# Batch 0's routing drain moved into batch 1's first pass, attention values kept in DRAM, last residual on VectorE

## The chip, the cores and the metric

One core of one Trainium2 chip runs the program. The metric is the device time of one execution in microseconds (us), taken as the median of several runs.

## What is computed

The input is two batches of 4096 tokens with 256 numbers each. A gated attention block comes first: layer norms, a projection to 64 query/key channels (four scaled and rotated heads of it), 512 values and 512 gates; inside groups of 64 tokens a squared-ReLU attention, and over the whole batch a linear attention through one 64 x 512 sum of key-value products. Its normalised output is added to `x`. Then a mixture of experts: 32 experts, 4 per token out of the best 4 of 8 groups, at most 1280 tokens per expert in the order of the tokens, and one shared expert for all tokens. The normalised sum is added again.

```python
qk, v, gate = silu(ln(x) @ Wqk + bqk), silu(ln(x) @ Wv + bv), silu(ln(x) @ Wg + bg)
attn    = relu(qq @ qk_.T / 64 + bias) ** 2           # in groups of 64
lin_kv  = einsum('bnd,bne->bde', lk, v) / n           # over the whole batch
out     = ln((gate * (attn @ v + lq @ lin_kv)) @ Wo + bo)
x       = x + ln(out)
x       = x + ln(experts(ln(x)) + shared(ln(x)))      # top 4 of 32, capacity 1280
```

Because `lin_kv` needs all tokens of a batch before any of its outputs, each batch is read in two passes.

## The kernel before

Each engine has its own instruction list, written out by hand, and semaphores order them. `attention` (L273) runs, for batch 0 and then batch 1, `pass_a` and `pass_b`, and after each of these four a meeting of all engines (`meet`, L264). The work goes in blocks of 512 tokens, 8 to a batch.

**First pass** (`pass_a`). For each block: VectorE takes statistics of the `x` rows (`x_stats`), POOL normalises them into `xn` (L499), TensorE transposes `xn` (L1402), ScalarE and VectorE split it into a high and a low half (`xh`, `xl`), which SP stores to DRAM. TensorE forms `u` (`queries`, L1418 to 1420), POOL multiplies it into four heads (L509, L514), VectorE rotates them (`rotate`, L1026 to 1032), TensorE transposes the heads (L1443), forms the values in three products of halves (L1407, L1390 to 1392) and adds up the key-value sum (L1426, L1427). The values `vt` of the whole batch stay in SBUF (L84), so do the attention weights `at` and the queries `lq`. VectorE's part of a step begins with `kb_low` (L1038).

**Second pass** (`pass_b`, with `blocks_b`, L294). It has 8 + 4 steps. In step `m`, block `m` is mixed (gates from `xh`, `xl`, reloaded from DRAM on POOL's queue into one buffer; then `kvd`, `kvl` and `vt`, L1541 to 1546) and multiplied by `wo` (L1578, L1580); block `m-1` is normalised (`stats` L1298, `norm` L840) and weighed by POOL (L549); block `m-2` gets its bias, its second norm and the residual (`add_x`, L1270, sum `x2`); block `m-3` its third norm into `rowb` and the store of `xf`; block `m-4` the routing: transposes (`turn_xf`, L1559), logits (L1567), `less_max`, `groups`, `experts`, `weights`, the count of hits (L1591 to 1594) and `slots`, which ends with `dsti` (L1235), semaphore `d_rec`; then POOL scatters 16 x 128 rows to their slots in DRAM (L481). TensorE's `turn_xf` of the next block waits for `d_rec` (L1556).

**The drain.** Steps 8 to 11 of a second pass have no mixing any more. TensorE is given chunks of the shared expert there (256 tokens each: `turn_e`, `up`, `down`, with `e_high`, `silu`, `h_high`, `e_low`, `product`, `h_low`):

```python
TAIL = ((4, 4, 4, 4), (3, 3, 3, 3))          # L282: chunks per drain step, batch 0 and batch 1
```

That is 16 chunks in batch 0's drain, 12 in batch 1's; the last 4 of 32 run after the attention, while the last scatter (L573), the filling of empty slots and the first expert's rows are under way. The shared weights are loaded and split at the start of each drain. Then come the 32 experts, 5 chunks each, their outputs added to `y_d` by POOL's indirect DMAs (L610).

**Last stage.** For each of 16 blocks of 512 tokens: SP loads `yt`, VectorE takes statistics (L1365), ScalarE the root (L909), VectorE `rs_c` and `nm_c` (L991, L993), ScalarE normalises (L912), POOL adds `x2r` into `yout` (L630), SP stores it.

## Time and profile before

| | us |
|---|---|
| median of 3 runs (lowest, highest) | 1950.69 (1944.63, 1953.76) |
| the profiled execution | 1959.0 |
| its span, first to last instruction | 1957.2 |
| TensorE busy, and mean granted clock | 1617.7, 0.889 |
| VectorE, ScalarE, POOL busy | 1082.8, 1003.1, 1019.9 |
| moved by DMA | 263.47 MB, 135 GB/s in the mean |

Times in rows are us from the start of the span. PE is TensorE, PEld its weight loads, DVE is VectorE, ACT is ScalarE, POOL is GpSimd, SP issues DMAs. The granted clock is a share of TensorE's higher level of 2.4 GHz; the lower one is 1.2 GHz. In the trace the first passes stand at about 39 to 207 and 556 to 725, the second passes with their mixing at 210 to 387 and 729 to 903, the drains behind them to 538 and 1047, the experts from 1094.6 to 1868.9, and the last stage behind that.

### The profile page before, as it was taken

The numbers are of one execution on the slowest core, as the hardware profiler recorded it, in microseconds if no ns is written. First come the engines' busy times: TensorE is split into PE (matmuls) and PEld (weight loads), VectorE is DVE, ScalarE is ACT, GpSimd is POOL, SyncE is SP. The second block draws the span as 40 slices with busy tenths as digits, with TensorE's granted clock in tenths as the row PEclk, the third lists the DMA queues.
The fourth block names the chain that finished last, engine by engine and source line by source line (L and its number), as shares of the span: only waits on it lengthen the run. The fifth ranks groups of instructions, "written<-read, shape, count | busy, mean of one in ns | idle before, by whom it ended". The sixth has DMA issues, their size and how long they took to land. (4 is left out here: it accounts for less than half of the span.)

```text
span 1957.2 us, 31230 instructions
## 1 busy us (share of the span) xinstructions
PE 1617.7 (83%) x11265; PEld 1509.3 (77%) x11265; DVE 1082.8 (55%) x3139; ACT 1003.1 (51%) x1824; POOL 1019.9 (52%) x779
## 2 busy tenths in 40 slices
PE   3788899868858889997566699999999999999900
PEld 2576788758847768877556699999999999999900
DVE  4767247655537762575544255555555555555556
ACT  2455356555435543565543255555555555555534
POOL 1433014845436321177446277776777777776644
PEclk7779999977858799997768799999999999999955
DMA  3221224555322221355322567677687767666555
GB/s 121 76 87 53 66 93 157 174 161 179 121 97 105 73 73 48 114 167 180 110 99 101 171 166 165 144 185 165 142 190 167 174 166 167 158 156 143 110 172 190
DMA packets 177481, 263.47 MB, mean 135 GB/s; under 512 B 38539, under 2 KB 124983, under 8 KB 175789
## 3 DMA queue, kind: packets, MB, share of 16 engines
q1 hardware_dynamic: 104736, 163.50, 25.9%
q0 software_dynamic: 67776, 90.72, 20.6%
q10 hardware_dynamic: 4816, 7.24, 1.3%
q8 instruction: 91, 1.49, 0.3%
q14 instruction: 62, 0.51, 0.1%
HBM read 137.13 MB, written 178.13 MB: 161 GB/s over the span
## 5 line engine op out<-in xcount | busy, mean ns | idle before, releaser
L610 POOL DMA_INDIRECT y_d<-eo,sx x320 | 501.8, 1568 | 242.5 <-ACT eo L870 129.8
L1390 PE MATMUL bank<-eh,wh 128*128 128x256 f32 x1536 | 459.2, 299 | 0.8 <-DVE el L1116 0.7
L1391 PE MATMUL bank<-el,wh 128*128 128x256 f32 x1536 | 442.3, 288 | 0.0
L1392 PE MATMUL bank<-eh,wl 128*128 128x256 f32 x1536 | 442.1, 288 | 0.0
L481 POOL DMA_INDIRECT xe_d<-row,dsti x256 | 263.6, 1030 | 155.7 <-issue 82.3
L1390 PEld LDWEIGHTS bank<-eh,wh 128*128 128x128 f32 x1536 | 303.7, 198 | 1.6 <-DVE el L1116 1.6
L1391 PEld LDWEIGHTS bank<-el,wh 128*128 128x128 f32 x1536 | 303.3, 197 | 0.0
L1392 PEld LDWEIGHTS bank<-eh,wl 128*128 128x128 f32 x1536 | 302.0, 197 | 0.0
L1121 DVE TENSOR_TENSOR hf<-bank,sa 128x512 f32<-128x512 f32 x192 | 132.4, 690 | 207.7 <-ACT sa L735 207.7
L735 ACT ACTIVATE sa<-bank 128x512 f32<-128x512 f32 x192 | 114.6, 597 | 235.9 <-PE bank L1392 235.8
L1390 PE MATMUL bank<-wh,hh 128*128 128x256 f32 x768 | 218.3, 284 | 6.8 <-DVE hl L1126 6.8
L1391 PE MATMUL bank<-wl,hh 128*128 128x256 f32 x768 | 217.9, 284 | 0.0
L1392 PE MATMUL bank<-wh,hl 128*128 128x256 f32 x768 | 217.8, 284 | 0.0
L740 ACT ACTIVATE hh<-hf 128x512 fp32r<-128x512 f32 x192 | 121.3, 632 | 177.9 <-DVE hf L1121 177.9
L1126 DVE TENSOR_TENSOR hl<-hf,hh 128x512 fp32r<-128x512 f32 x192 | 133.0, 693 | 133.9 <-ACT hh L740 133.9
L1116 DVE TENSOR_TENSOR el<-bank,eh 128x512 fp32r<-128x512 f32 x192 | 132.2, 688 | 121.0 <-ACT eh L730 121.0
L1390 PEld LDWEIGHTS bank<-wh,hh 128*128 128x128 f32 x768 | 147.9, 193 | 7.5 <-DVE hl L1126 7.5
L1391 PEld LDWEIGHTS bank<-wl,hh 128*128 128x128 f32 x768 | 148.0, 193 | 0.0
L1392 PEld LDWEIGHTS bank<-wh,hl 128*128 128x128 f32 x768 | 148.0, 193 | 0.0
L730 ACT ACTIVATE eh<-bank 128x512 fp32r<-128x512 f32 x192 | 114.2, 595 | 37.4 <-PE bank L1479 37.4
L870 ACT ACTIVATE eo<-bank,sx 128x256 f32<-128x256 f32 x320 | 131.6, 462 | 1.8 <-PE bank L1392 1.8
L499 POOL TENSOR_SCALAR xn<-xa,rs_a,nm_a 128x256 f32<-128x256 f32 x64 | 40.7, 646 | 157.9 <-DVE nm_a L993 157.8
(227 smaller groups left out, 3322.5 us busy)
## 6 DMA issues: line engine op xcount, KB each, us to landing
xg<-xe_d SPq DMA_DIRECT2D x160, 289.0 KB, 3.1
wld<-in_w SPq DMA_DIRECT2D x96, 256.0 KB, 4.7
xa<-in_x SPq DMA_DIRECT2D x16, 512.0 KB, 4.7
xh_d<-xh SPq DMA_DIRECT2D x16, 512.0 KB, 2.6
xl_d<-xl SPq DMA_DIRECT2D x16, 512.0 KB, 3.3
xh<-xh_d POOLq DMA_DIRECT2D x16, 512.0 KB
xl<-xl_d POOLq DMA_DIRECT2D x16, 512.0 KB
xb<-in_x SPq DMA_DIRECT2D x16, 512.0 KB, 5.3
```

Of the source, the lines that this page charges most:

```text
L481: pool.indirect_dma_start(xe_d, bass.IndirectOffsetOnAxis(ap=dsti[q][:, j:j + 1], axis=0), rowb[q][:, j // TOPK, :], None, bounds_check=NS ...
L610: pool.indirect_dma_start(y_d, bass.IndirectOffsetOnAxis(ap=sx[buf][:, t, 0:1], axis=0), eo[buf][:, t, :], None, bounds_check=NT - 1, oob_ ...
L730: nc.scalar.activation(eh[q][:, :, :], bank[bk][:, :].rearrange("p (k n) -> p k n", k=KD), ACT.Copy) \
L735: nc.scalar.activation(sa[q][:, :, :], bank[bk][:, :].rearrange("p (k n) -> p k n", k=KD), ACT.Silu) \
L740: nc.scalar.activation(hh[q][:, :, :], hf[q][:, :, :], ACT.Copy).then_inc(a_hh, 1)
L870: ins = nc.scalar.activation(eo[buf][:, t, :], bank[6 + c % 2][:, t * D:(t + 1) * D], ACT.Copy, scale=sx[buf][:, t, 1:2].bitcast(F32))
L1116: nc.vector.tensor_tensor(el[q][:, :, :], bank[bk][:, :].rearrange("p (k n) -> p k n", k=KD), eh[q][:, :, :].bitcast(F32), ALU.subtract).t ...
L1121: nc.vector.tensor_tensor(hf[q][:, :, :], bank[bk][:, :].rearrange("p (k n) -> p k n", k=KD), sa[q][:, :, :], ALU.mult).then_inc(d_hf, 1)
L1126: nc.vector.tensor_tensor(hl[q][:, :, :], hf[q][:, :, :], hh[q][:, :, :].bitcast(F32), ALU.subtract) \
L1390: nc.tensor.matmul(dst_, ah, bh, start=start, stop=False, **kw)
L1391: nc.tensor.matmul(dst_, ah, bl, start=False, stop=False, **kw)
L1392: return nc.tensor.matmul(dst_, al, bh, start=False, stop=stop, **kw)
```

## The change

The order of the stages becomes the following. A step of `step_both` holds a first-pass step of batch 1 and a drain step of batch 0.

```diff
-            for b in range(NBATCH):
-                pass_a(b)
-                meet(eng, name, b * 2 + 2)
-                pass_b(b)
-                meet(eng, name, b * 2 + 3)
+            first_a(0)
+            for m in range(NB):
+                step_a(m, m)
+            last_a(0)
+            meet(eng, name, 2)
+            first_b(0)
+            for m in range(NB):
+                step_b(m, m, stages(m))
+            for m in range(LAG):
+                step_both(NB + m, m, stages(NB + m))
+            for m in range(LAG, NB):
+                step_a(NB + m, m)
+            last_a(1)
+            meet(eng, name, 3)
+            first_b(1)
+            for m in range(NB):
+                step_b(NB + m, m, stages(m))
+            for m in range(NB, NB + LAG):
+                step_tail(NB + m, m, stages(m), list(range(sum(TAIL[:m - NB]), sum(TAIL[:m - NB + 1]))))
+            last_b()
+            meet(eng, name, 4)
...
-        TAIL = ((4, 4, 4, 4), (3, 3, 3, 3))
-        NTAIL = tuple(sum(t) for t in TAIL)
+        TAIL = (7, 7, 7, 7)
+        NTAIL = sum(TAIL)
```

All 28 chunks of the shared expert that ran in drains now run in batch 1's drain, 7 to a step, and the shared weights are loaded and split once. Steps 5 to 7 of batch 0's second pass also begin batch 1: load, statistics, normalising of blocks 8 and 9, `turn_x`, `queries`, `heads` and `rotate` of block 8, statistics of block 10. The instruction lists of a woven step, first VectorE's, then TensorE's:

```diff
+            def step_both(g, m, on):
+                routing = Own(dve, o_rt, (g - 4) * 10)
+                kb_low(g)
+                q_low(g)
+                if on[2]:
+                    add_bias(g - 2)
+                x_low(g + 1, 5)
+                q_and_k(g)
+                if on[2]:
+                    stats_2(g - 2)
+                if on[3]:
+                    stats_3(g - 3)
+                if on[1]:
+                    stats_1(g - 1)
+                v_low(g, 0)
+                v_low(g, 1)
+                x_stats(g + 3)
+                less_max(g - 4, routing, 2, TB * QK)
+                groups(g - 4, routing)
+                v_low(g, 2)
+                v_low(g, 3)
+                if on[3]:
+                    scales(0, g)
+                rotate(g + 1)
+                experts(routing)
+                scores(g)
+                x_scale(g + 3)
+                weights(g - 4)
+                if on[2]:
+                    add_x(g - 2, on[3])
+                slots(g - 4, 2, TB * QK + TB * E)
```

```diff
+            def step_both(g, m, on):
+                if m == 0:
+                    pe.wait_ge(a_yo, NB * 2)
+                    pe.wait_ge(d_lg, NB - 4)
+                turn_x(g + 1, 5)
+                if m > 0:
+                    pe.wait_ge(a_v, g * TB)
+                turn_xf(g - 4, 0)
+                if m > 0:
+                    add_kv(g - 1, 2)
+                    add_kv(g - 1, 3)
+                turn_heads(g, m)
+                pe.wait_ge(a_u, g + 1)
+                if m > 0:
+                    pe.wait_ge(d_rec, g - 4)
+                queries(g + 1)
+                pe.wait_ge(a_xft, (g - 4) * KD + KD)
+                project_all(g, m, range(0, TB // 2))
+                pe.wait_ge(a_u, g + 2)
+                logits(g - 4, 2, TB * QK)
+                project_all(g, m, range(TB // 2, TB))
+                score_products(g)
...
+                first_kv(g, m)
+                count(g - 4, 2, TB * QK + TB * E)
```

ScalarE's woven step is `x_out`, `turn`, `keys`, `x_high`, `silu_u`, four `values`, `expo`, `roots`, `sqrt_x`, then (behind VectorE's `scales`) `norm_3`, `norm_2`, `norm_1`. POOL's is `normalise`, `heads`, `weigh_rows` and, from the second step on, half a block's scatter, so that the scatters of blocks 4 to 7 reach into the plain first-pass steps and the second pass of batch 1. A step of the drain that is left, first VectorE's list, then TensorE's:

```diff
+            def step_tail(g, m, on, sh):
+                routing = Own(dve, o_rt, (g - 4) * 10)
+                if on[2]:
+                    add_bias(g - 2)
+                    stats_2(g - 2)
+                if on[3]:
+                    stats_3(g - 3)
+                if on[1]:
+                    stats_1(g - 1)
+                if m == NB:
+                    split_w(0, 0)
+                    e_low(0, 0, 0)
+                shared(sh[0])
+                if on[3]:
+                    scales(1, g)
+                shared(sh[1])
+                shared(sh[2])
+                less_max(g - 4, routing, 6, 0)
+                groups(g - 4, routing)
+                shared(sh[3])
+                experts(routing)
+                weights(g - 4)
+                if on[2]:
+                    add_x(g - 2, on[3])
+                shared(sh[4])
+                shared(sh[5])
+                slots(g - 4, 7, 0)
+                if g - 4 == NBLK - 1:
+                    empties()
+                for n in sh[6:]:
+                    shared(n)
```

```diff
+            def step_tail(g, m, on, sh):
+                if m == NB:
+                    turn_e(0, 0, xs[0], lambda: shared_in(0))
+                shared(sh[0])
+                shared(sh[1])
+                pe.wait_ge(d_lg, g - 4)
+                pe.wait_ge(d_rec, g - 4)
+                turn_xf(g - 4, 6)
+                shared(sh[2])
+                logits(g - 4, 6, 0)
+                for n in sh[3:6]:
+                    shared(n)
+                count(g - 4, 7, 0)
+                for n in sh[6:]:
+                    shared(n)
```

The values: `vt` shrinks from 8 blocks to two buffers of one block. Each first-pass step stores its block (1 MB) to `vt_d`; each second-pass step loads the next one on SP's queue. `xh` and `xl` now have two buffers in the second pass too, and `rowb` has four instead of three.

```diff
-        vt = sb("vt", [P, NB * TB, H], F32, cA)
+        vt = [sb(f"vt{i}", [P, TB, H], F32, c1) for i in range(2)]
...
+            def store_v(g):
+                sp.wait_ge(a_v, g * TB + TB)
+                sp.dma_start(vt_d[g, :, :], vt[g % 2][:, :, :]).then_inc(st_vt[g % 2], 16)
...
+            def last_a(b):
                 for s in (st_xh, st_xl):
                     sp.wait_ge(s, (b + 1) * (16 * NB))
+                for q in range(2):
+                    sp.wait_ge(st_vt[q], (b + 1) * (8 * NB))
+                sp.wait_ge(d_vl, (b + 1) * (NB * TB))
+                load_v(b * NB)
...
+            def step_b(g, m, on):
+                if m < NB - 1:
+                    sp.wait_ge(p_lo, g * KH)
+                    load_v(g + 1)
...
+                if on[3]:
+                    store_xf(g - 3)
+                if on[2]:
+                    store_x2(g - 2)
+                    load_x(xb, g - 1, ld_xb)
...
```

The last stage: POOL's addition goes, VectorE adds in place into `x2r`, between the statistics of a block and its `inverse`.

```diff
-                nc.gpsimd.tensor_tensor(yout[n % 2][:, :, :], yt[n % GC][:, :, :], x2r[:, n, :, :], ALU.add).then_inc(g_out, 1)
+            def add_rows(n):
+                dve.wait_ge(a_cn, n + 1)
+                nc.vector.tensor_tensor(x2r[:, n, :, :], yt[n % GC][:, :, :], x2r[:, n, :, :], ALU.add).then_inc(d_out, 1)
...
                 stats(Own(dve, o_c, n), lambda t: yt[n % GC][:, t, :], st_c[q], mv_c[q], TB, d_cst)
+                if n > 0:
+                    add_rows(n - 1)
                 dve.wait_ge(a_csd, n + 1)
                 inverse(Own(dve, o_cr, n), sd_c[q], rs_c[q], nm_c[q], mv_c[q], d_crs)
+            add_rows(NF - 1)
```

## Rows read from the trace of the kernel before

**Rows 1.** The page, busy time and share of the span by engine.

```profile
PE 1617.7 (83%) x11265; PEld 1509.3 (77%) x11265; DVE 1082.8 (55%) x3139; ACT 1003.1 (51%) x1824; POOL 1019.9 (52%) x779
```

**Rows 2.** Busy time by stretch: engines with counts, clock, DMA share, GB/s.

```profile
207.00:386.80 179.80, 164.92 (x932) 143.46 (x932) 95.35 (x409) 91.36 (x145) 68.13 (x65) 0.97 0.39 127
386.80:565.60 178.80, 124.39 (x850) 118.03 (x848) 91.01 (x395) 87.34 (x144) 77.50 (x79) 0.78 0.43 146
...
903.30:1046.60 143.30, 91.05 (x659) 87.18 (x658) 76.08 (x358) 72.53 (x118) 75.75 (x72) 0.76 0.37 122
1046.60:1094.60 48.00, 17.00 (x113) 16.19 (x113) 9.89 (x22) 8.27 (x15) 26.17 (x26) 0.66 0.45 156
1094.60:1868.90 774.30, 768.72 (x6448) 768.31 (x6448) 410.06 (x895) 442.98 (x898) 533.23 (x347) 1.00 0.68 158
1868.90:1957.20 88.30, 0.00 (x0) 0.00 (x0) 60.02 (x176) 36.29 (x80) 38.97 (x18) 0.50 0.56 193
...
611.60:693.90 82.30, 72.52 (x338) 60.15 (x337) 58.79 (x111) 44.20 (x72) 34.70 (x30) 0.79 0.23 81
```

**Rows 3.** Waits of TensorE, total, times, longest: 387 to 557, then 903 to 1095.

```profile
PE bank L1402 <- POOL xn L499: 9.1, 1, 9.1
...
PE bank L1559 <- DVE dsti L1235: 37.9, 4, 13.4
```

**Rows 4.** Timeline: last output product, first chunk of batch 1's drain, the fifth block.

```profile
386.68 1.89 PE L1580 MATMUL bank<-wo,og 128*128 128x256 f32 x8
...
916.45 1.09 PE L1479 MATMUL bank<-cst,xs 128*128 128x128 f32 x4
...
659.56 0.61 DVE L1038 TENSOR_TENSOR pb<-hr,pb 128x256 fp32r<-128x256 f32 x1 [0.46 <-ACT pb L703]
```

**Rows 5.** Groups by line, POOL, 49 to 207: busy, mean ns, idle before.

```profile
L514 POOL TENSOR_TENSOR hd<-hd,bet 128x1024 f32<-128x1024 f32 x8 | 19.1, 2391 | 0.6
...
L499 POOL TENSOR_SCALAR xn<-xa,rs_a,nm_a 128x256 f32<-128x256 f32 x24 | 16.1, 683 | 51.4 <-DVE nm_a L993 51.4
```

**Rows 6.** The page, DMA issues: size each, median us to landing.

```profile
xa<-in_x SPq DMA_DIRECT2D x16, 512.0 KB, 4.7
xh_d<-xh SPq DMA_DIRECT2D x16, 512.0 KB, 2.6
```

**Rows 7.** Batch 1's drain: busy times, 910.2 to 1046.6; VectorE's groups, 913 to 1060.

```profile
sum 136.40, PE 89.00 PEld 85.56 DVE 70.25 ACT 65.70 POOL 70.28; mean PE 22.25 PEld 21.39 DVE 17.56 ACT 16.42 POOL 17.57
...
L1116 DVE TENSOR_TENSOR el<-bank,eh 128x512 fp32r<-128x512 f32 x14 | 9.5, 682 | 16.4 <-ACT eh L730 16.4
L1121 DVE TENSOR_TENSOR hf<-bank,sa 128x512 f32<-128x512 f32 x13 | 9.0, 691 | 24.0 <-ACT sa L735 24.0
L1126 DVE TENSOR_TENSOR hl<-hf,hh 128x512 fp32r<-128x512 f32 x12 | 8.3, 692 | 8.4 <-ACT hh L740 8.4
```

**Rows 8.** Timeline of VectorE, the residual sum in the last mixing step.

```profile
391.06 1.22 DVE L1270 TENSOR_TENSOR x2b<-yn,xb 128x1024 f32<-128x1024 f32 x1 [0.28 <-ACT yn L779]
```

**Rows 9.** DMA issues from 280 to 400.

```profile
xb<-in_x SPq DMA_DIRECT2D x5, 512.0 KB, 5.9
```

**Rows 10.** Waits of TensorE from 288.7 to 386.8.

```profile
PE bank L1390 <- DMA xl<-xl_d: 3.7, 2, 3.4
```

**Rows 11.** Timeline of the last stage, two blocks, and its last `nm_c`.

```profile
1895.43 2.34 POOL L630 TENSOR_TENSOR yout<-yt,x2r 128x1024 f32<-128x1024 f32 x1 [2.33 <-ACT yt L912]
...
1895.65 2.13 DVE L993 SCALAR_TENSOR_TENSOR nm_c<-mv_c,rs_c 128x4 f32<-128x4 f32 x1
...
1900.09 2.34 POOL L630 TENSOR_TENSOR yout<-yt,x2r 128x1024 f32<-128x1024 f32 x1 [2.33 <-ACT yt L912]
...
1947.01 0.16 DVE L993 SCALAR_TENSOR_TENSOR nm_c<-mv_c,rs_c 128x4 f32<-128x4 f32 x1
```

**Rows 12.** Groups by line, VectorE, 555 to 740: busy, mean ns, idle before.

```profile
L1043 DVE TENSOR_TENSOR vl<-vt,vh 128x512 fp32r<-128x512 f32 x32 | 32.4, 1040 | 22.5 <-ACT vh L687 22.5
```

More of the change, by code:

```diff
@@ L429, in _ @@
                 load_g(0, c, c)
-            for n in range(sum(NTAIL), NC):
+            for n in range(NTAIL, NC):
                 store_z(n)
@@ L716, in pass_a, with step_a, last_a @@
+            def step_a(g, m):
+                if m < NB - 1:
+                    x_out(g + 1, 5)
+                keys(g, m)
+                if m < NB - 1:
+                    x_high(g + 1, 5)
+                    silu_u(g + 1)
+                for t in range(TB):
+                    values(g, t)
+                if m < NB - 3:
+                    sqrt_x(g + 3)
+            def last_a(b):
                 act.wait_ge(p_kv, (b + 1) * (NB * TB))
@@ new lines, in step_both @@
+            def step_both(g, m, on):
+                x_out(g + 1, 5)
+                turn(g - 4, 0)
+                keys(g, m)
+                x_high(g + 1, 5)
+                silu_u(g + 1)
+                for t in range(TB):
+                    values(g, t)
+                expo(g - 4)
+                if on[3]:
+                    roots(g, on)
+                sqrt_x(g + 3)
+                if on[3]:
+                    scales(0, g)
+                    norm_3(g - 3)
+                if on[2]:
+                    norm_2(g - 2, on[3])
+                if on[1]:
+                    norm_1(g - 1, on[2])
@@ L872, in weighted @@
                 ins.then_inc(a_eo, 1)
-            e_high(sum(NTAIL), 0, 0)
-            for n in range(sum(NTAIL), NC):
+            e_high(NTAIL, 0, 0)
+            for n in range(NTAIL, NC):
                 e_high(n + 1, (n + 1) % 2, (n + 1) % 2)
@@ new lines, in best4 @@
+            def best4(own_, src, val, marked):
+                for t in range(TB):
+                    ins = nc.vector.max(val[:, t, :], src[:, t, :])
+                own_.step(ins)
+                own_.wait()
+                own_.step(nc.vector.memset(val[:, :, TOPK:8], HUGE))
+                own_.wait()
+                nc.vector.memset(gate_cell[:, :], 0.0)
+                for t in range(TB):
+                    ins = nc.vector.match_replace(marked[:, t, :], val[:, t, :], src[:, t, :], 1.0)
+                own_.step(ins)
+                own_.wait()
@@ L1327, in _, with last_b @@
+            def last_b():
+                pass
+            attention(dve, "dve", first_a, step_a, last_a, first_b, step_b, step_both, step_tail, last_b)
+            e_low(NTAIL, 0, 0)
+            for n in range(NTAIL, NC):
                 e_low(n + 1, (n + 1) % 2, (n + 1) % 2)
@@ new lines, in queries @@
+            def queries(g):
+                pe.wait_ge(a_xt, g + 1)
+                for t in range(TB):
+                    dst_ = bank[2][:, t * QK:(t + 1) * QK]
+                    nc.tensor.matmul(dst_, ones_f, qb_f[:, :], start=True, stop=False)
+                    for k in range(KD):
+                        ins = nc.tensor.matmul(dst_, xta[:, k, t * P:(t + 1) * P], wq[:, k, :], start=False,
+                                               stop=(k == KD - 1))
+                ins.then_inc(p_u, 1)
@@ L1506, in shared_in, with shared @@
                 pe.wait_ge(ld_c[n % GC], n // GC * 16 + 16)
[L1508 to L1510 removed]
+            def shared(n):
+                q = n % 2
                 def arrived():
@@ L1650, in turn_g @@
                 turn_e(n, c % 2, xg[c % NXB], arrived)
-            turn_c(sum(NTAIL))
-            for n in range(sum(NTAIL), NC):
+            turn_c(NTAIL)
+            for n in range(NTAIL, NC):
                 if n < NC - 1:
```

1530 lines of the change are left out of this document (781 added, 749 removed).

## Prediction

> **What bounds the kernel now.** I read the page's busy times first, then a table of busy time by stage, then TensorE's waits in the stages that look thin, then single steps. The page says that no one engine fills the span: TensorE is busy 83% of it, the others about half [rows 1]. The table by stage shows where the rest lies [rows 2]. The 32 experts (1094.6 to 1868.9) keep TensorE busy 768.72 of 774.30 us at a granted clock of 1.00; the change does not touch them. Thin are four stretches. From the last output product of batch 0's second pass (386.8) to the second steady step of batch 1's first pass (565.6), TensorE works 124.39 of 178.80 us at a clock of 0.78, between its levels 1.2 and 2.4 GHz. The drain of batch 1 (903.3 to 1046.6) has 91.05 busy of 143.30 at 0.76. The 48.00 us from there to the first expert have 17.00. The last stage has none: VectorE is busy 60.02 of 88.30.
>
> TensorE's waits name the causes [rows 3]: in batch 1's drain 37.9 us for `dsti`, the end of the routing chain on VectorE, since the next block's transposes queue behind it; and between the batches 9.1 us for the first normalised rows of batch 1, which nothing covers.
>
> **The woven first pass.** I measure to the moment when VectorE takes up the fifth block of batch 1's first pass, now 659.56 [rows 4]. Between 386.8 and there lie today one drain with 16 shared chunks, a meeting of all engines, the start of a pass and four first-pass steps. Afterwards the chunks are gone from it, the meeting too, and the four steps carry the drain.
>
> Start: in step 7 of the second pass VectorE gains the statistics of two blocks, the low halves, the rotation; the chain that ends last runs through POOL. Scales come late by some 7 us (about 393), then rows normalised 2, table and `u` 2, two head products 2 x 2.4, the rows of block 9 4 x 0.68 [rows 5], the load of block 10 4.7 [rows 6], statistics and root 3: VectorE can begin the first woven step near 414. Bounds 405 (hidden behind the routing already there) and 422 (POOL and load each late once).
>
> Work of the four steps: a plain first-pass step has 58.79 / 4 = 14.7 us of VectorE in a period of 82.3 / 4 = 20.6 [rows 2]. The routing of a drain is the 70.25 us of VectorE from slots to slots in batch 1's drain, less 12 chunks of 0.692 + 0.691 + 0.682 = 2.07: 45 us for four blocks [rows 7]. Floor: 58.8 + 45 = 104. Ceiling: nothing overlaps: 82.3 + 136.4 - 12 x 4.77 = 162, that is the steps and batch 1's drain without its chunks of 4.77 (768.72 us for 6448 matmuls, 40 to a chunk) [rows 2, 7]. VectorE has 26 us in the mean of these steps; TensorE 18.1 and some 3; ScalarE 11.1 and less than 16.4, in which chunks are; POOL 8.7 and less than 17.6, since half of the scatters go to later steps: VectorE is nearest to full. I take 133, that is 78% of VectorE: above the 71% of a plain step, since two independent chains alternate, and short of full, since `queries` still waits for the last block's slots and `less_max` for `queries`. End: 414 + 133 = 547, a gain of **112 us** (bounds 659 - 422 - 162 = 75 and 659 - 405 - 104 = 150).
>
> **The tail.** The 28 chunks now all stand in batch 1's drain, 16 more than today. TensorE's floor: 27 chunks before the last slots, 27 x 4.77 = 129, and the routing's own matmuls, (91.05 x 0.76 - 12 x 4.77) = 12 at full clock; it starts near 919, as the first chunk today stands at 916.45 [rows 4], and slots take 2: 1062 against 1046.6, a loss of 15. Ceiling: all 16 x 4.77 = 76 in addition. In between: VectorE's routing stands in lumps of 2 to 5 us between chunks, of which a chunk's slack (4.77 - 2.07) swallows about two; that leaves about 18 us of stalls in four steps, and the clock, 0.76 there today, some 6 more. I take **-40** (-15 to -76).
>
> **Smaller terms.** *Values through DRAM.* At the end of each first pass the last 1 MB is stored, waited for, and block 0's is loaded before a mix can use it. Half the size takes 2.6 to store and 4.7 to load [rows 6]. Part of that chain lies beside the sum of the K-V product and block 0's gate products; I take 3 us a batch, between nothing and most of the 7.3: **-6** (0 to -12). Within a pass the load of a block is issued once the block before the last has been mixed and SP is past its wait for `x2`. That sum starts at 391.06, three us after the output products of 386.68 have run out [rows 4, 8]; a step has 179.8 / 8 = 22.5 us [rows 2], so the load has some 17. A 512 KB load beside the scatters took 5.9 [rows 9], twice that is 11.8: it costs nothing while that cover holds, and each us beyond it otherwise. The stores go out in first-pass steps, where the DMA share is 0.23 [rows 2], on SP's queue behind the `xh`, `xl` stores and ahead of the next step's. *Second buffer for `xh`, `xl`.* TensorE waited 3.7 us for `xl` in batch 0 [rows 10]: **+3** for both batches, as the values' 1 MB a block now shares the DMA engines (0 to +6). *Last stage.* POOL's additions follow each other at 1900.09 - 1895.43 = 4.66 us. In each period stands a `nm_c` of 2.13, which is 0.16 when POOL is silent: it ends with POOL's 2.34 addition [rows 11]. VectorE's addition of 1024 elements costs 1.22 [rows 8] and lies on the path instead, some 0.1 of hand-over with it, less the ScalarE root beside it, about 0.2 (estimate): 4.66 - 1.97 + 1.22 - 0.1 = 3.8, so 0.86 a block, 13 for sixteen, and the end comes one shorter addition earlier: **+14** (10 to 17; the lower end if VectorE's statistics of the next block no longer fit beside the normalising). *Hand-over to the experts.* The last scatter stands behind the meeting of all engines, and now a whole chunk lies between the slots and that meeting, where today there is its end: **-5** (0 to -8). One load and split of the shared weights less costs nothing to drop: it lies in a wait.
>
> **Sum.** 112 - 40 - 6 + 3 + 14 - 5 = 78 us. The profiled execution took 1959.0 (span 1957.2 and 1.8 around it), 8.3 above the median of 1950.7; 78 off each gives 1881 and **1873**. The latter is the forecast.
>
> **Rivals.**
> *It does not weave.* The engines' queues are in order, TensorE's transposes of a drained block wait for the last norm of the step before, and `queries` for its slots. If each step runs its two chains one after the other, both ceilings hold: 75 - 76 + 6 = 5 us won, 1946. For it: 37.9 us of today's waits are such a chain. Against: VectorE has an order written out in which the other chain's work stands in each gap. Chance 0.14, of which 0.08 ends between 1910 and 1941 (half woven).
> *VectorE is held up by POOL.* While POOL's addition runs, `nm_c` takes 2.13 instead of 0.16 [rows 11], and `vl` has a mean of 1040 ns [rows 12] where `hl`, of the same size, has 692 [rows 7]. That mean is in my 14.7. A woven step gives VectorE more such operations beside POOL's heads, normalising and weighing: if each of POOL's in four steps (2.7 and 4.8 [rows 5], and once 2.4 to weigh) holds it up for its whole length, that is 32 us, less the 16 x 0.35 = 6 that the four plain steps hold already: 26 more, 1899. Chance 0.10. The Trainium skill (SBUF — State Buffer, "Who interferes with whom") has it as a rule that a VectorE instruction with two SBUF inputs and a GpSimd instruction reading SBUF exclude each other for a whole instruction; by that rule the term would go towards this end, and the trace agrees on the lock, but `vl` shows it hitting for a fifth of what it could (6 of 30 us in four steps).
> *Near both floors.* VectorE almost full in the woven steps (115) and 25 lost in the tail: 78 + 18 + 15 = 111 won, with the small terms at their good ends 130: 1820 to 1840. Chance 0.10; no stage of this kernel has an engine but TensorE that full.
> *The values come late (slower).* Place: `load_v` on SP's queue. If a load lands more than 17 us after its issue, each us beyond costs 14 us, as 14 blocks wait. It cancels the gain at 22.6 us and makes the kernel slower by over 0.5% from 23.3; at 25, 14 x 8 - 78 = 34 lost, 1985. For it: SP holds the load behind a wait for VectorE, and the scatters of 2048 rows a block share the DMA engines. Against: 512 KB took 5.9 us beside those scatters [rows 9]. Chance 0.08.
>
> **Numbers.** Forecast 0.58, rivals 0.14, 0.10, 0.10 and 0.08. A measurement of this kernel tells about 0.5% from no change (its three runs spread over 9 us): 1941 and 1960. Faster: 0.58 + 0.10 + 0.10 + 0.08 + 0.01 = 0.87; same 0.06, from the unwoven end and a little of the late loads; slower 0.07. The range 1826 to 1920 holds the forecast with its bounds (112 and -40 each off by some 25 in opposite or equal direction), the POOL rival, the half woven cases and most of the near-floor one.
>
> **What would show it.** Right: VectorE busy about 26 of each 33 us in four steps that run from about 414 to 547; no wait for the first `xn` of batch 1; a tail of about 185 us with TensorE waiting for `el` and `hl` in pieces of 2 to 4 us, not for `dsti`; a period of 3.8 us at the end with `nm_c` near 0.2. Wrong: woven steps of 40 us with TensorE waiting for `row` or slots (no weaving); `vl`, `hr` or `yb` far above their medians (POOL); TensorE waiting for `vt` before the mixes (late values).

## The result and the profile after

The changed kernel takes **1884.16 us** in the median of four runs (1882.66 to 1885.16); the kernel before, with a run more than was shown, 1949.58 (1944.63 to 1953.76). The ratio is 0.9669, with a 95% interval of 0.9646 to 0.9692: 65.4 us faster. The forecast was 1873 with a range of 1826 to 1920.

The profiled execution of the kernel after took 1884.49 us, its span 1882.7, so the two profiled executions differ by 74.5 us; the one of before, with 1959.0, was slower than all timed runs of that kernel. Busy times on the page of the kernel after, to be read beside [rows 1]:

```profile
PE 1563.2 (83%) x11265; PEld 1461.8 (78%) x11265; DVE 1080.5 (57%) x3152; ACT 984.5 (52%) x1809; POOL 989.1 (53%) x763
```

The shares hardly move. The instructions are nearly the same ones; the stretches in which no engine was full have become shorter. Busy time by stretch in the kernel after (engines with counts, granted clock, DMA share, GB/s), beside [rows 2]: from the last output product of batch 0 to the first woven step, the four woven steps, the rest of batch 1's first pass, its second pass, the last drain, the hand-over to the first expert, the experts, the last stage.

```profile
394.80:422.40 27.60, 9.43 (x73) 8.99 (x71) 9.84 (x32) 9.49 (x19) 17.77 (x14) 0.63 0.44 144
422.40:548.00 125.60, 80.53 (x474) 67.31 (x473) 104.99 (x400) 69.27 (x115) 72.06 (x64) 0.80 0.43 152
548.00:628.90 80.90, 59.16 (x296) 46.92 (x297) 50.14 (x79) 35.34 (x59) 46.99 (x40) 0.87 0.51 186
628.90:799.50 170.60, 160.59 (x936) 139.88 (x935) 95.15 (x421) 90.80 (x146) 79.64 (x75) 1.00 0.49 165
799.50:984.10 184.60, 154.17 (x1266) 151.90 (x1264) 108.08 (x390) 101.06 (x174) 76.80 (x72) 0.90 0.42 134
984.10:1036.90 52.80, 20.38 (x141) 18.83 (x139) 11.21 (x24) 10.58 (x19) 26.41 (x26) 0.72 0.43 146
1036.90:1811.20 774.30, 768.69 (x6448) 768.28 (x6448) 410.08 (x895) 442.66 (x898) 533.85 (x347) 1.00 0.69 158
1811.20:1882.70 71.50, 0.00 (x0) 0.00 (x0) 50.96 (x192) 36.30 (x80) 1.56 (x2) 0.50 0.69 238
```

The second row is the new piece: VectorE works 104.99 of 125.60 us there, more than any other engine. The experts take 774.3 us as before. With the same marks in both traces (VectorE's `kb_low` of a block, the first product that uses `vt`, the last product with `wo`, the last `dsti`, the first expert's transposes), the 74.5 us come about so; a plus is time won:

| stretch | before | after | won | predicted |
|---|---|---|---|---|
| start to the last block of batch 0's first pass | 195.5 | 190.1 | +5.4 | 0 |
| from there to its first mix | 17.7 | 25.8 | -8.1 | -3 |
| second pass of batch 0, to its last output product | 175.4 | 178.9 | -3.5 | with the next |
| from there to the fifth block of batch 1 | 271.0 | 153.2 | +117.8 | +112 and +1.5, two rows |
| to the last block of batch 1's first pass | 54.7 | 51.3 | +3.4 | 0 |
| from there to its first mix | 17.9 | 29.6 | -11.7 | -3 |
| second pass of batch 1 | 172.8 | 170.6 | +2.2 | +1.5 |
| last drain | 141.6 | 184.6 | -43.0 | -40 |
| last slots to the first expert | 48.0 | 52.8 | -4.8 | -5 |
| experts | 774.3 | 774.3 | 0 | 0 |
| last stage | 88.3 | 71.5 | +16.8 | +14 |
| span | 1957.2 | 1882.7 | +74.5 | +78 |

TensorE's waits in the kernel after (total, times, longest; from 395 to 548, from 799 to 1040, and at the two meetings between the passes, 195 to 216 and 600 to 630), to be read beside [rows 3]:

```profile
PE bank L1794 <- DVE hit L1299: 40.9, 4, 17.5
PE bank L1594 <- POOL xn L529: 16.7, 1, 16.7
...
PE bank L1683 <- DMA xg<-xe_d: 25.7, 1, 25.7
PE bank L1683 <- DVE el L1226: 19.6, 9, 6.1
PE bank L1683 <- DMA xs<-xf_d: 15.2, 2, 10.8
...
PE bank L1583 <- POOLq L259: 11.2, 1, 11.2
...
PE bank L1583 <- POOLq L259: 14.9, 1, 14.9
```

The 37.9 us for `dsti` in the last drain are gone, what is left there is for `el` and, 10.8 us at its start, for the first rows of the chunks. In the woven steps TensorE waits for VectorE's hits, once in each step: 17.5 us in the first, 7.1 to 8.2 in the others. The two waits at L259, the meeting of all engines, were not forecast: they were 3.7 and 3.8 us. The last stage (timeline: start, length, engine, line), beside [rows 11]:

```profile
1841.87 1.23 DVE L1547 TENSOR_TENSOR x2r<-yt,x2r 128x1024 f32<-128x1024 f32 x1 [0.41 <-ACT yt L1020]
...
1845.52 1.22 DVE L1547 TENSOR_TENSOR x2r<-yt,x2r 128x1024 f32<-128x1024 f32 x1 [0.35 <-ACT yt L1020]
...
1846.87 0.16 DVE L1101 SCALAR_TENSOR_TENSOR nm_c<-mv_c,rs_c 128x4 f32<-128x4 f32 x1
```

A block every 3.65 us in place of 4.66, with `nm_c` at 0.16.

### The profile page after: what moved, and what is told of

Read it like the earlier page. It is cut to its first block, busy times and chain, and to the rows that moved or that the text cites. A ratio compares the mean times of both kernels' runs of the same rounds, so it can differ in the third digit from the quotient of the medians.

```text
span 1882.7 us, 31222 instructions
## 1 busy us (share of the span) xinstructions
PE 1563.2 (83%) x11265; PEld 1461.8 (78%) x11265; DVE 1080.5 (57%) x3152; ACT 984.5 (52%) x1809; POOL 989.1 (53%) x763
## 4 chain that ended last, share of the span: by engine, by line
PE 65%; DVE 14%; ACT 7%; POOL 4%; issue 4%; DMA 3%; POOLq 2%; SPq 0%; ACTq 0%; DVEq 0%
PE bank L1583 16%; PE bank L1585 16%; PE bank L1584 16%; PE bank L1683 4%; PE bank L1783 3%; POOL xe_d L513 3%; DVE vl L1151 2%; PE bank L1751 2%; ACT yt L1020 2%; PE bank L1612 2%; POOLq L259 1%; DVE st L1089 1%; DMA xa<-in_x 1%; DVE x2r L1547 1%; DVE st_a L1089 1%
## 5 line engine op out<-in xcount | busy, mean ns | idle before, releaser
L576 POOL TENSOR_TENSOR yb<-yb,w2b 128x1024 f32<-128x1024 f32 x16 | 38.1, 2383 | 182.9 <-ACT yb L826 182.8
```

## Experiments

Each is the kernel after with the edit shown; the last joins several. Their medians stand against 1884.2 us; since executions of the same code differ by some us (last section), the stretches of the table are compared as well.

### Is it the weaving? `unwoven`

```diff
             for m in range(LAG):
                 step_both(NB + m, m, stages(NB + m))
-            for m in range(LAG, NB):
+            for m in range(NB):
                 step_a(NB + m, m)
```

with `step_both` cut to its drain half on every engine, for example on TensorE (the order of its waits on `d_rec`, `a_u` and `d_xl` moves along):

```diff
-                turn_x(g + 1, 5)
...
                 turn_xf(g - 4, 0)
...
                 logits(g - 4, 2, TB * QK)
...
                 count(g - 4, 2, TB * QK + TB * E)
```

> The kernel after, but each engine first runs the four drain steps of batch 0 and then the four first-pass steps of batch 1, where the woven steps have both in one; the chunks stay in the last drain. The prediction's ceiling for four steps without overlap was 162 us, the woven steps took 125.6 us. Theory A (weaving fills gaps of two chains of waits): the fifth block of batch 1 begins some 36 us later: 1910 to 1930 us, with TensorE busy under half of the drain steps. Theory B (the gain comes only from the chunks being moved and the meeting being gone, and an engine is full either way): within 10 us of the kernel after, 1880 to 1894 us.

Measured: 1892.08 us (1891.4 to 1898.7), 0.9701 of before (0.9667 to 0.9734), 7.9 us slower than the kernel after. The time is theory B's: the drain and the first-pass steps, run one after the other, cost little more than woven. No engine is full in the drain steps, though. The busy times of its stretches (first drain step with what leads to it, the other three drain steps, four plain first-pass steps):

```profile
402.00:447.00 45.00, 10.97 (x84) 9.90 (x82) 27.33 (x117) 19.59 (x34) 31.87 (x25) 0.56 0.45 151
447.00:486.70 39.70, 19.56 (x122) 18.03 (x122) 30.78 (x200) 17.19 (x30) 25.88 (x27) 0.51 0.41 142
486.70:562.70 76.00, 65.87 (x334) 53.01 (x335) 59.64 (x117) 44.21 (x71) 26.88 (x23) 0.90 0.37 139
```

From the last output product to the fifth block are 160.7 us here, 153.2 in the kernel after and 271.0 before. That takes the 117.8 apart. Batch 0's drain needs 45.0 + 39.7 = 84.7 us without its 16 chunks; before, with them, 388.6 to 537.7 = 149.1: **64.4** is the chunks, 4.0 each, with the load and split of the shared weights that went with them. Before, 38.8 us pass from the drain's last slots (537.7) to the first block of batch 1 (576.5): meeting, load, statistics, normalising. Here both fall on 486.7: **38.8** for the meeting that is gone and the start of batch 1 that now lies in the second pass. Where one of these ends and the other begins is a matter of counting, since a part of batch 1's start stands in the 84.7; their sum, 103.2, is not. The four steps take 76.0 in place of 83.1: **7.1**. VectorE's work in them is the same (59.64 here, 58.70 before); TensorE's granted clock is 0.90 in place of 0.79, and the section on why the prediction was right comes back to it. Putting the drain into the first-pass steps adds only **7.5**. The drain alone is quick once no chunks stand in it: 39.7 / 3 = 13.2 us a step, with VectorE busy 30.78 of 39.70, and the start of batch 1 lies beside its first step, so little is left for weaving to fill.

### What holds the meeting between the passes? `parts_behind` and `early_values`

```diff
             def last_a(b):
...
                 load_parts(b * NB)
-                load_parts(b * NB + 1)
...
             def first_b(b):
-                pass
+                load_parts(b * NB + 1)
```

> The kernel after, with one edit: the halves of block 1 are loaded behind the meeting between the passes, not ahead of it. In the kernel after, TensorE waits 11.2 us (batch 0) and 14.9 us (batch 1) there, against 3.7 us in each batch before. Theory A (POOL's loads): POOL leaves the meeting's drain only when its own loads have landed; four of them, 2 MB, share the DMA engines with the store and the load of 1 MB of values, and the last lands at 211.99, TensorE goes on at 212.46. With two loads in place of four TensorE goes on near 207 in batch 0, some 4 to 5 us earlier in each batch: 1874 to 1877 us. Theory B (the values): SP's store, wait and load of the values set it, the load lands at 212.29; then nothing changes, 1883 to 1886 us.

Measured: 1872.91 us (1871.9 to 1876.5), 0.961 of before (0.9575 to 0.9644), 11.3 us faster than the kernel after. Theory A: POOL's own loads hold the meeting. TensorE's waits at the two meetings in this kernel:

```profile
PE bank L1582 <- POOLq L259: 5.7, 1, 5.7
...
PE bank L1582 <- POOLq L259: 9.8, 1, 9.8
```

From the last block to the first mix are 20.9 and 24.4 us, 4.9 and 5.2 less than in the kernel after.

```diff
             def step_a(g, m):
...
+                if m == NB - 1:
+                    sp.wait_ge(st_vt[0], (g // NB + 1) * (8 * NB))
+                    sp.wait_ge(d_vl, g * TB)
+                    load_v(g - m)
                 store_v(g)
...
             def last_a(b):
...
-                for q in range(2):
-                    sp.wait_ge(st_vt[q], (b + 1) * (8 * NB))
-                sp.wait_ge(d_vl, (b + 1) * (NB * TB))
-                load_v(b * NB)
```

(the wait for block 7's store goes to the first step of the second pass).

> The kernel after, with one edit: block 0's values are loaded as soon as block 6's store, which uses the same buffer, has landed, a step before the end of the first pass, and the meeting does not wait for block 7's store any more. Theory A (POOL's four loads hold the meeting): only 1 MB less of DMA work stands beside them, 2 to 3 us in each batch: 1878 to 1881 us. Theory B (the chain of store, wait and load of the values holds it): the wait of TensorE falls back to the 3.7 us of the kernel before in both batches, 7.5 and 11.2 us won: 1864 to 1868 us.

Measured: 1881.12 us (1880.2 to 1882.2), 3.0 us faster. The wait at the first meeting is 9.2 us, the stretches 23.6 and 28.8, that is 2.2 and 0.8 less. Theory B falls; A's cause holds, at the size it was given in batch 0 and below that in batch 1. What keeps TensorE back is not the chain of store, wait and load of the values but that POOL stands in the meeting until its own loads have landed, and POOL's list now issues four of them there where it issued two. In the trace of the kernel after the fourth lands at 211.99 and TensorE goes on at 212.46. In batch 1 POOL's drain ends 4.5 us after its last load has landed (620.72, 625.26). That is so in all eleven traces with the new order, where eight of POOL's scatters stand shortly ahead of these loads; at the first meeting, with no scatter ahead, the drain ends 0.1 to 0.2 us after the landing, and in the kernel before, which has none near either meeting, 0.1 and 0.8. The change moved these scatters there; that they are the cause is likely, but no run without them tests it.

### Do the values cost time inside the second pass? `vt_twice`

```diff
             def load_v(g):
 
+                if g % NB > 0:
+                    sp.dma_start(vx_d[g, :, :], vt_d[g, :, :]).then_inc(st_vx, 16)
                 sp.dma_start(vt[g % 2][:, :, :], vt_d[g, :, :]).then_inc(ld_vt[g % 2], 16)
```

> The kernel after, with a second transfer added: ahead of each load of values inside a second pass (14 of them) 1 MB of values is also copied from DRAM to DRAM on the same queue. In the kernel after these loads land 13.0 to 24.8 us before the first product that uses them. Theory A (the loads are covered with room to spare): they land later by 5 to 10 us and cost nothing, 1882 to 1888 us. Theory B (the second pass is at the edge of what its DMA engines carry, and whatever comes later holds TensorE): TensorE waits for the values or for the halves of x in each block, 14 times 2 us or more, 1910 us or above.

Measured: 1884.36 us (1881.0 to 1886.8), no difference. The loads behind the copies took 7.6 to 12.0 us and landed 8.3 us or more ahead of their first product. Theory A: 1 MB a block through DRAM is covered, with room for a copy of another.

### The last stage: `pool_add`

```diff
-                if n > 0:
-                    add_rows(n - 1)
...
+            pool.wait_ge(ld_r, 16 * NF)
+            for n in range(NF):
+                pool.wait_ge(a_cn, n + 1)
+                nc.gpsimd.tensor_tensor(x2r[:, n, :, :], yt[n % GC][:, :, :], x2r[:, n, :, :], ALU.add).then_inc(d_out, 1)
```

> The kernel after, with POOL adding the residual in the last stage again (into x2r, as VectorE does now). Theory A (VectorE's small nm_c is held while POOL adds): nm_c goes from 0.16 to about 2.1 us, the period from 3.65 to about 4.66 us, sixteen times 1.0 and a longer last addition: 16 to 18 us slower, 1900 to 1902 us. Theory B (the stage went faster because the outputs leave from x2r and no buffer of POOL's has to come free): the period stays near 3.65 us, 1883 to 1887 us.

Measured: 1900.67 us (1897.4 to 1903.6), 0.9751 of before (0.9716 to 0.9785), 16.5 us slower than the kernel after; the stage takes 88.8 us. Theory A: POOL's addition holds VectorE up. Its timeline:

```profile
1824.28 2.34 POOL L678 TENSOR_TENSOR x2r<-yt,x2r 128x1024 f32<-128x1024 f32 x1 [2.21 <-ACT yt L1025]
...
1828.82 2.34 POOL L678 TENSOR_TENSOR x2r<-yt,x2r 128x1024 f32<-128x1024 f32 x1 [2.21 <-ACT yt L1025]
...
1829.17 2.00 DVE L1106 SCALAR_TENSOR_TENSOR nm_c<-mv_c,rs_c 128x4 f32<-128x4 f32 x1
```

VectorE's instruction on 4 numbers a partition starts 0.35 us after POOL's addition, lasts 2.00 us and ends with it; the period is 4.54.

### What does a chunk cost in the last drain? `tail24`

```diff
-        TAIL = (7, 7, 7, 7)
+        TAIL = (6, 6, 6, 6)
...
-            for n in range(NTAIL, NC):
+            for n in range(NTAIL, NTAIL + GC):
                 load_c(n)
```

(the rows of the last four chunks are loaded as buffers come free).

> The kernel after, with 6 chunks in each step of the last drain in place of 7, and so 8 in place of 4 behind it, where TensorE waits 25.7 us for the first expert's rows. Theory A (TensorE is nearly full in the last two steps of the drain, 36.87 of 38.9 and 36.41 of 37.3 us, so that a chunk costs its 4.77 us there, and something between nothing and 4.77 in the first two; the first expert is held by the scatters and not by chunks): the drain 9.5 to 19 us shorter, the stretch from the last slots to the first expert as before, 52.8 us: 1865 to 1875 us. Theory B (the chunks that move only fill the wait at a low clock, and the first expert comes later by as much): 1880 to 1886 us.

Measured: 1865.34 us (1865.1 to 1865.8), 0.9569 of before (0.9526 to 0.9611), 18.8 us faster than the kernel after. Theory A: in the drain the four chunks cost time, behind it they do not. The drain takes 169.4 us; in the nine profiles that keep seven chunks a step it takes 178.4 to 185.6. The hand-over, with 8 chunks in it, is even shorter, 47.9 in place of 52.8. Drain and hand-over of this kernel by busy time, and TensorE's wait for the first expert's rows:

```profile
800.60:970.00 169.40, 133.94 (x1132) 131.15 (x1131) 101.12 (x380) 93.89 (x161) 75.33 (x72) 0.92 0.42 135
970.00:1017.90 47.90, 35.78 (x273) 34.84 (x273) 18.19 (x33) 17.68 (x32) 26.32 (x26) 0.91 0.58 200
```

```profile
PE bank L1689 <- DMA xg<-xe_d: 7.0, 1, 7.0
```

TensorE's wait for those rows falls from 25.7 to 7.0 us: four chunks were paid for in the drain that had a free place behind it. And with 6 chunks no chunk stands between the last slots and the meeting any more: the scatters begin 2.5 us after the slots in place of 7.2.

### What makes the first woven step long? `scatter_late` and `scatter_split`

The four woven steps of the kernel after take 40.4, 31.6, 27.3 and 26.3 us. In the first, POOL's scatters of block 3 stand ahead of the normalising that frees `xa` for the next load (timelines of POOL and VectorE, kernel after):

```profile
415.91 1.00 POOL L513 DMA_INDIRECT xe_d<-row,dsti  x1 [1.73 <-DVE dsti L1344]
...
435.64 0.97 POOL L513 DMA_INDIRECT xe_d<-row,dsti  x1 [0.31 <-issue]
436.65 2.15 POOL L529 TENSOR_SCALAR xn<-xa,rs_a,nm_a 128x256 f32<-128x256 f32 x4
...
443.08 1.41 DVE L1089 BATCH_NORM_STATS2 st_a<-xa 128x6 f32<-128x256 f32 x4 [9.26 <-DMA xa<-in_x]
```

Sixteen scatters hold POOL for 20.7 us; VectorE then stands 9.26 us before the statistics of rows that are not there, with the routing behind them on its list, and TensorE waits 17.5 us for the hits. The first trial moves all 16 behind the first step's other work:

```diff
                 step_a(g, m)
                 if on[1]:
                     weigh_rows(g - 1)
+                if m == 0:
+                    scatter(3, 0)
+                    scatter(3, 1)
```

> The kernel after, with block 3's 16 scatters on POOL's list moved from the end of the second pass of batch 0 to behind the normalising, the heads and the weighing of the first woven step. There they run from 415.9 to 436.6, and the rows of block 10 are normalised behind them; the load of block 11 waits for that, VectorE 9.3 us for this load, and TensorE 17.5 us for VectorE's hits. Theory A (POOL's queue sets the first woven step, 40.4 us long against 31.6 for the second): VectorE's wait for the load of block 11 goes, the step falls to 30 to 33 us, 7 to 10 us won: 1874 to 1878 us. Theory B (the wait only moves: the scatters then stand before the next step's normalising and the norms of block 7 wait for them): less than 3 us won, 1881 to 1885 us.

Measured: 1881.9 us (1880.8 to 1889.4), no clear difference; the steps take 31.0, 40.9, 27.4 and 26.3. Theory B: the wait moves one step on. The second trial moves the second half only, to where POOL stood idle:

```diff
                 step_a(g, m)
+                if m == 0:
+                    scatter(3, 1)
                 if on[1]:
                     weigh_rows(g - 1)
```

> The kernel after, with the second half only of block 3's scatters (8 of 16) moved from the end of batch 0's second pass to the first woven step, behind its normalising and heads and ahead of the weighing, where POOL stood idle from 431 to 446 in the run with all 16 moved. Theory A (VectorE's order is good and POOL's list alone makes a woven step 40 us long, wherever 16 scatters stand between two normalisings): the first step falls to 30 to 33 us and the second stays at 31.6: 7 to 10 us won, 1874 to 1877 us. Theory B (something else of the first step, or the number of scatters in the woven steps, sets the sum of the four steps): one of the first two steps stays near 40 us, less than 3 us won, 1881 to 1885 us.

Measured: 1876.8 us (1873.2 to 1880.9), 0.9622 of before (0.9577 to 0.9668), 7.4 us faster; the steps take 31.9, 30.0, 28.1 and 26.2, together 116.1 in place of 125.6. Theory A: POOL's list made the first step long. The first woven step of this kernel:

```profile
426.60:458.50 31.90, 22.24 (x116) 18.29 (x114) 30.14 (x116) 23.20 (x39) 24.26 (x22) 0.79 0.45 163
```

VectorE is now busy 30.14 of 31.90 us: the engine that the prediction named is nearly full in this step as soon as POOL's list does not starve it. From the last output product to the fifth block are 27.7 + 116.1 = 143.8 us; against the 160.7 of `unwoven` the weaving is then worth at most 17, since `unwoven` has all 16 scatters in the old place and was not run with half of them moved.

### The hand-over: `scatter_first`

```diff
             def last_b():
-                pass
+                pool.drain().then_inc(ph["pool"], 1)
+                scatter(NBLK - 1, 0)
+                scatter(NBLK - 1, 1)
```

(the two scatters behind the attention go, and in the last meeting POOL only waits).

> The kernel after, with POOL reporting to the last meeting of all engines first and then issuing the last block's scatters at once, where now they stand behind the meeting. In the kernel after the last slots are ready at 984.1 and the scatters begin at 991.3. Theory A (the chain from the last slots over scatters, fills and the load of rows to the first expert sets this stretch): the first expert 6 to 7 us earlier, 1877 to 1879 us. Theory B (TensorE's last five chunks and their loads fill the time, or the earlier scatters only meet the chunks' loads): less than 2 us won, 1882 to 1885 us.

Measured: 1878.58 us (1875.8 to 1880.5), 0.964 of before (0.9597 to 0.9683), 5.6 us faster. The scatters begin at 983.3, 0.8 us after the last slots, and the hand-over takes 45.9 us in place of 52.8. Theory A: the chain of scatters, fills and the load sets this stretch, and one chunk and a meeting stood ahead of it.

### A version from the experiments: `combo1`

It has the edits of `parts_behind`, `early_values`, `tail24`, `scatter_split` and `scatter_first`, and three more: block 0's halves loaded a step before the end of a first pass, POOL's list at the end of batch 0's second pass as below, and the chunks' first rows loaded ahead of the last `x2` stores.

```diff
+                if g == NB - 1:
+                    normalise(NB + 1)
+                    heads(NB)
                 if on[1]:
                     weigh_rows(g - 1)
...
-                if g == NB - 1:
-                    heads(NB)
-                    normalise(NB + 1)
```

> The kernel after, with seven edits together: block 0's values and halves loaded a step before the end of each first pass and block 1's halves behind the meeting; POOL's list at the end of batch 0's second pass in the order rows of block 9, heads of block 8, weighing; half of block 3's scatters in the first woven step; 6 chunks in each step of the last drain and 8 behind it; the chunks' first rows loaded ahead of the last stores of x2; POOL's report to the last meeting ahead of the last scatters. Theory A (the terms lie in different stages and add up): the end of each first pass 5 to 10 us shorter than in the kernel after, the stretch from the last output product of batch 0 to the first woven step 27.6 to about 21 us, the woven steps 125.6 to about 117, the last drain 184.6 to about 166, and from there to the first expert 52.8 to about 44: some 55 us, 1825 to 1840 us. Theory B (what is won in one stage is lost in the next, above all ahead of the first expert, where 8 chunks at a low clock now take as long as the scatters): 1845 to 1860 us.

Measured: **1836.19 us** (1834.1 to 1836.8), 0.9418 of before (0.9375 to 0.9462), 48 us faster than the kernel after. Theory A: most of the gains add up. Three of its stretches (to the first woven step, the woven steps, hand-over):

```profile
386.80:407.70 20.90, 8.95 (x69) 8.24 (x67) 11.66 (x33) 9.41 (x20) 13.41 (x11) 0.71 0.51 175
407.70:528.40 120.70, 85.54 (x478) 72.00 (x477) 108.31 (x401) 69.13 (x115) 76.01 (x67) 0.77 0.45 160
...
940.90:988.00 47.10, 35.52 (x273) 34.58 (x272) 18.45 (x34) 17.67 (x32) 27.16 (x26) 0.91 0.60 204
```

The ends of the first passes take 17.9 and 18.8 us, again as in the kernel before. POOL's order brings the first woven step 6.7 us nearer (27.6 to 20.9), but the first step then takes 34.8 us where `scatter_split` had 31.9. VectorE's `vl` in that step, first here, then in `scatter_split`:

```profile
L1166 DVE TENSOR_TENSOR vl<-vt,vh 128x512 fp32r<-128x512 f32 x4 | 5.8, 1485 | 0.0
```

```profile
L1153 DVE TENSOR_TENSOR vl<-vt,vh 128x512 fp32r<-128x512 f32 x4 | 2.7, 716 | 0.0
```

Four of them at a mean of 1485 ns in place of 716 are 3.1 us, all of the difference. The first two, 4.49 us together, stand beside POOL's head products in `combo1`; in `scatter_split` these end at 437.00, where the first `vl` has begun at 436.74 (timelines of `combo1`):

```profile
417.08 2.36 POOL L549 TENSOR_TENSOR hd<-u,gam 128x1024 f32<-128x1024 f32 x1
...
418.32 4.49 DVE L1166 TENSOR_TENSOR vl<-vt,vh 128x512 fp32r<-128x512 f32 x2
...
419.52 2.74 POOL L554 TENSOR_TENSOR hd<-hd,bet 128x1024 f32<-128x1024 f32 x1
```

VectorE was hardly idle in the step (33.06 of 34.80 us busy), so the us by which POOL holds it up are us of the step. The Trainium skill (SBUF — State Buffer, "Who interferes with whom") has the rule for it, two SBUF inputs on VectorE against a GpSimd instruction that reads SBUF; these rows agree. The earlier load of the chunks' rows shows no gain of its own: the drain takes 167.7 us against 169.4, and TensorE waits longer for `el` in its place. Of the hand-over little is won over `tail24` (47.1 against 47.9): with 8 chunks in it TensorE is busy 35.5 of 47.1 us, and two ways of shortening it overlap.

## Why the prediction was right, and where it was not

The forecast lies 11 us under the median, well within the range. Its sum, 78, stands against 74.5 between the two profiled executions. The other 8 us come from taking 78 off the median too: before's profiled execution was 9.4 us above its median of 1949.58, after's 0.3 above.

**Luck in the sum.** The values cost 13.8 us more than forecast, and most of that was made up by plain first-pass steps that came out shorter, which was not forecast: 5.4 us in batch 0 and 3.4 in batch 1. The 7.1 us of `unwoven` are of this kind too. A plain step of before and one of after, the third of batch 0 in each:

```profile
99.55:121.16 21.61, 19.83 (x86) 16.47 (x85) 14.11 (x30) 11.23 (x18) 6.86 (x6) 0.74 0.21 73
```

```profile
99.42:117.27 17.85, 14.83 (x85) 11.72 (x85) 15.24 (x31) 11.21 (x19) 7.05 (x6) 0.98 0.40 147
```

The work is the same; at a granted clock of 0.74 TensorE is busy 19.83 of 21.61 us and the step is 3.8 us longer than at 0.98. The change is not the reason in batch 0: in `unwoven`, whose first pass there has the code of the kernel after, the third step is again 21.7 us at 0.74, and the stretch takes 196.3. The prediction read a plain step as one in which VectorE has 29% to spare; at the lower clock TensorE is what fills it.

**The woven first pass, right as a sum, in part wrong in its reason.** Predicted was the first woven step near 414, 133 us for four, the end at 547; measured 422.4, 125.6 and 548.0; second pass and woven stretch together won 114.3 of the 113.5 forecast. The two misses cancel: the start came 8.4 us late, just past its bound of 422, and the steps took 7.4 us less. VectorE's work was 104 by the prediction and 104.99 in the trace. The start was late through POOL's list (kernel after):

```profile
402.02 2.34 POOL L576 TENSOR_TENSOR yb<-yb,w2b 128x1024 f32<-128x1024 f32 x1 [6.50 <-ACT yb L826]
...
409.06 5.12 POOL L529 TENSOR_SCALAR xn<-xa,rs_a,nm_a 128x256 f32<-128x256 f32 x4
```

POOL stands 6.50 us for rows that it is to weigh; then weighing, two head products and the four rows of block 9, 5.12 us in place of the 2.7 forecast, follow one behind another, and TensorE waits 16.7 us for these. The prediction had the head products and the rows, but not the weighing ahead of them; with the weighing last, in `combo1`, the stretch is 6.7 us shorter. The scatters of block 3 it put nowhere: they made the first step long, and `scatter_split` gives back 9.5 us of the four.

**The ceiling, and with it the rival "does not weave", were wrong.** The prediction took 162 us for four steps without overlap and thought that the start of batch 1 came on top. `unwoven` measures 160.7 including it. The rival's 1946 would have had to be 1892: it added the worst end of the tail to the worst end of the woven steps, though `unwoven`, which does not weave, has a last drain of 181.4 us, no longer than the kernel after. The change wins by moving chunks from a place where one costs 4.0 us to one where it costs 43.0 / 16 = 2.7, by removing a meeting and a cold start (38.8), and by some 7.5 of weaving; 7.1 more came with the clock.

**The tail, right.** -40 predicted, -43.0 measured, and with the mechanism named: waits for `el` in pieces (19.6 us, nine times), no more for `dsti`; the first two drain steps hold 16.7 of them, in the last two TensorE is busy 36.8 of 38.8 and 36.5 of 37.4 us at a clock of 1.00. That chunks cost most where TensorE is full was read off and held in `tail24`: four fewer give back 9 to 16 us, by which of the nine drains one compares with.

**The values: the term that was mis-sized, by a factor of three.** "-6 (0 to -12)" for both boundaries; measured -8.1 and -11.7, together -19.8. Inside the pass the claim of no cost held (13.0 to 24.8 us of room, loads of 4.8 to 8.5 us). At the boundary the prediction looked at SP's store and load, and did not count that POOL's `last_a` now issues a second pair of loads ahead of the meeting; taking that pair out gives back 10.1 us of the two stretches, the early load of the values 3.0, and all early loads together 18.7. Some 4 us of the 11.7 are the time by which POOL's drain in batch 1 outlasts the landing, which the prediction did not count either.

**Smaller terms.** The second buffer for `xh` and `xl`: TensorE's waits for `xl` went from 3.7 to 0.9 us in batch 0, and from 1.9 to 2.4 in batch 1, so that none of the 2.2 won in batch 1's second pass is shown to be theirs; 1.5 a batch was forecast. The last stage: 3.65 a block in place of 3.8, 16.8 in place of 14; `pool_add` gives back 16.5. The hand-over: -4.8 for -5, a chunk and a meeting, as `scatter_first` shows.

**The other rivals.** "VectorE is held up by POOL" did not come at its price: `vl` has a mean of 989 ns in the woven steps, 16 x 0.3 = 4.8 us above 692, where 32 were feared for all such operations, and VectorE's whole work there is the 105 us of the floor; it became visible in `combo1`, where VectorE was nearly full. "The values come late" is refuted by `vt_twice`. "Near both floors" was half true: the woven steps ran closer to VectorE's floor than forecast, the tail did not.

## What to carry to other kernels

When two stages are merged, price each half alone first: what the merged stage wins may be a meeting, a cold start and a load of foreign work that went elsewhere, and not the overlap. List what is issued on every queue between two neighbouring steps, scatters and loads on POOL's above all; sixteen indirect transfers ahead of one small operation stalled three engines here. Put filler work where an engine waits for something that the filler cannot delay: here, behind the last drain. And look at the granted clock of a stretch before its length is put down to the change.

## What was not expected of the hardware

POOL left a meeting only when the loads that it had issued had landed: the last at 211.99 us, TensorE on at 212.46, and two loads less let it go 5 us earlier. With eight scatters shortly ahead of the loads it left 4.5 us after the last landing. One indirect scatter of 128 rows keeps POOL for 1.3 us (20.7 us for the sixteen that begin at 415.91).

Identical code differed between executions, least from the first expert on. In the profiles of the kernel after and its variants the first pass of batch 0 up to its last block took 189.4 to 196.3 us, the last drain with seven chunks a step 178.4 to 185.6, the second pass of batch 1 in those that do not touch it 169.8 to 172.9; from the first expert to the end it was 845.6 to 846.0 in all but `pool_add`. A comparison of stretches is therefore worth more here than one of single totals, and of first passes only beside their granted clock.
